# Attention and routed experts on eight cores: rows of maxima through the sync engine's queue, pair 0 placed head by head, the last store in two pieces

## The diff under test

The sync engine issues the DMAs of the rows of maxima, in its own order of work, where ScalarE issued each behind its copy. The placements of pair 0 are issued for head 0 first and then for head 1; head 0 has a semaphore of its own. Step 0 waits for head 0 alone, the tiles of maxima of head 1 for the stacks of head 1, and the first step of head 1 for the rest. The second output store is split into one store for each of its two tiles.

```diff
         def stacks_placed(pair):
-            return s_kq[pair % STACKS], 16 * 8 * placed_before(pair)
+            return s_kq[pair % STACKS], 16 * (8 * placed_before(pair) - 4 * in_first_head(pair))
         def second_stacks_placed(pair):
-            return s_lo1[pair % STACKS], 16 * 2 * placed_before(pair)
+            return s_lo1[pair % STACKS], 16 * (2 * placed_before(pair) - in_first_head(pair))
+        FIRST_HEAD = 16 * 5
...
-            place_q_high(0)
-            place_k_high(0)
-            place_q_low(0)
-            place_k_low(0)
-            place_k_high(1)
+            def place_row(pair, h):
+                sp.wait_ge(s_mr, ROWS_AT[pair, h] + 1)
+                sp.dma_start(q_max[HEAD:HEAD + 1, pair % STACKS, h, :], mrow[:, pair % 2, h, :]).then_inc(s_row[h], 16)
+
+            for h in range(2):
+                place_q_high(0, [h])
+                place_k_high(0, [h])
+                place_q_low(0, [h])
+                place_k_low(0, [h])
+            place_k_high(1, [0])
+            place_row(0, 0)
+            place_k_high(1, [1])
             place_q_high(1)
             place_q_low(1)
             place_k_low(1)
             for g in range(TOTAL):
                 use = through_bank7(g)
+                if use and use[0] == "rows":
+                    place_row(use[1], use[2])
...
                 if a == 0:
                     sp.wait_ge(s_cb, EXPERTS)
+                    sp.dma_start(out[:, 0:HT, :], xb[:, 0:HT, :]).then_inc(s_out[0], 16)
                 else:
-                    sp.wait_ge(s_last, HT)
-                sp.dma_start(out[:, HT * a:HT * (a + 1), :], xb[:, HT * a:HT * (a + 1), :]).then_inc(s_out[a], 16)
+                    for t in range(HT):
+                        sp.wait_ge(s_last, t + 1)
+                        sp.dma_start(out[:, HT + t, :], xb[:, HT + t, :]).then_inc(s_out[1], 16)
...
-                if g == FIRST_USE[pair]:
+                if g == 0:
+                    pe.wait_ge(s_first, FIRST_HEAD)
+                if g == FIRST_USE[pair, 1 if pair == 0 else 0]:
+                    pe.wait_ge(*stacks_placed(pair))
                     pe.wait_ge(*second_stacks_placed(pair))
...
                 nc.scalar.activation(mrow[:, pair % 2, h, :], psum[0:QT, 7, 0:P], ACT.Copy,
                                      bias=HEADROOM / SCALE, scale=-1.0).then_inc(s_mr, 1)
-                act.wait_ge(s_mr, i + 1)
-                act.dma_start(q_max[HEAD:HEAD + 1, pair % STACKS, h, :], mrow[:, pair % 2, h, :]).then_inc(s_row[h], 16)
```

More of the change, by code:

```diff
@@ L293, in build_program @@
         s_mx, s_red = sem("max_scores_ready"), sem("tile_max_done")
+        s_first = sem("first_head_placed")
         s_mt, s_mr = sem("max_transposed"), sem("max_rows_ready")
@@ L350, in placed_before, with in_first_head @@
             return pair // STACKS + 1
+        def in_first_head(pair):
+            return 1 if pair % STACKS == 0 else 0
         def stacks_placed(pair):
-            return s_kq[pair % STACKS], 16 * 8 * placed_before(pair)
+            return s_kq[pair % STACKS], 16 * (8 * placed_before(pair) - 4 * in_first_head(pair))
         def second_stacks_placed(pair):
-            return s_lo1[pair % STACKS], 16 * 2 * placed_before(pair)
+            return s_lo1[pair % STACKS], 16 * (2 * placed_before(pair) - in_first_head(pair))
+        FIRST_HEAD = 16 * 5
         def proj_bank(i):
@@ L393, in sync_program, with stack_signal, place_k_high, place_k_low @@
                 sp.dma_start(b2_sb[r:r + EXPERTS, :], dram["b2"]).then_inc(s_small, 16)
-            def place_k_high(pair):
+            def stack_signal(pair, h):
+                return s_first if (pair, h) == (0, 0) else s_kq[pair % STACKS]
+            def place_k_high(pair, heads=range(2)):
                 b = pair % STACKS
                 sp.wait_ge(s_phi, PROJ_AT[pair, "k1"] + 1)
-                for h in range(2):
+                for h in heads:
                     r = slice(h * HEAD, (h + 1) * HEAD)
-                    sp.dma_start(k_stack[0:HEAD, b, h, :], k_nat[r, pair % 2, 0, :]).then_inc(s_kq[b], 16)
-                    sp.dma_start(k_stack[HEAD:P, b, h, :], k_nat[r, pair % 2, 0, :]).then_inc(s_kq[b], 16)
-            def place_k_low(pair):
+                    for half in range(2):
+                        sp.dma_start(k_stack[half * HEAD:(half + 1) * HEAD, b, h, :],
+                                     k_nat[r, pair % 2, 0, :]).then_inc(stack_signal(pair, h), 16)
+            def place_k_low(pair, heads=range(2)):
                 b = pair % STACKS
@@ L408, in place_k_low, with place_q_high, place_q_low @@
                 sp.wait_ge(*low_done((pair, "k1")))
[L409 to L413, removed]
+                for h in heads:
+                    sp.dma_start(k_one[0:HEAD, b, h, :], k_nat[h * HEAD:(h + 1) * HEAD, pair % 2, 1, :]
+                                 ).then_inc(s_first if (pair, h) == (0, 0) else s_lo1[b], 16)
+            def place_q_high(pair, heads=range(2)):
                 b = pair % STACKS
                 sp.wait_ge(s_phi, PROJ_AT[pair, "q"] + 1)
-                for h in range(2):
+                for h in heads:
                     high = q_nat[h * HEAD:(h + 1) * HEAD, pair % 2, 0, :].unsqueeze(1).to_broadcast([HEAD, 2, QUERIES])
-                    sp.dma_start(q_both[0:HEAD, b, h, :, :], high).then_inc(s_kq[b], 16)
-            def place_q_low(pair):
+                    sp.dma_start(q_both[0:HEAD, b, h, :, :], high).then_inc(stack_signal(pair, h), 16)
+            def place_q_low(pair, heads=range(2)):
                 b = pair % STACKS
                 sp.wait_ge(*low_done((pair, "q")))
-                for h in range(2):
-                    sp.dma_start(q_stack[HEAD:P, b, h, :],
-                                 q_nat[h * HEAD:(h + 1) * HEAD, pair % 2, 1, :]).then_inc(s_kq[b], 16)
-            place_q_high(0)
-            place_k_high(0)
-            place_q_low(0)
-            place_k_low(0)
-            place_k_high(1)
+                for h in heads:
+                    sp.dma_start(q_stack[HEAD:P, b, h, :], q_nat[h * HEAD:(h + 1) * HEAD, pair % 2, 1, :]
+                                 ).then_inc(stack_signal(pair, h), 16)
+            def place_row(pair, h):
[9 more added lines that the diff above has]
+            place_k_high(1, [1])
             place_q_high(1)
@@ L457, in sync_program @@
                     sp.wait_ge(s_cb, EXPERTS)
+                    sp.dma_start(out[:, 0:HT, :], xb[:, 0:HT, :]).then_inc(s_out[0], 16)
                 else:
-                    sp.wait_ge(s_last, HT)
-                sp.dma_start(out[:, HT * a:HT * (a + 1), :], xb[:, HT * a:HT * (a + 1), :]).then_inc(s_out[a], 16)
-            for a in range(2):
-                sp.wait_ge(s_out[a], 16)
+                    for t in range(HT):
+                        sp.wait_ge(s_last, t + 1)
+                        sp.dma_start(out[:, HT + t, :], xb[:, HT + t, :]).then_inc(s_out[1], 16)
+            sp.wait_ge(s_out[0], 16)
+            sp.wait_ge(s_out[1], 16 * HT)
         def project(pe, what):
@@ L842, in projection_high @@
                     act.wait_ge(*stacks_placed(pair - 2))
+                if pair == 2:
+                    act.wait_ge(s_first, FIRST_HEAD)
                 if (pair, piece) == (2, "k0"):
@@ L1124, in projection_low @@
                     return
+                if pair == 2:
+                    dve.wait_ge(s_first, FIRST_HEAD)
                 if pair >= 2:
```

## The program it belongs to

```python
def attn(x, Wq, bq, Wk, bk, Wv, bv, Wo, bo, gamma, beta):      # 16 heads of 64
    q, k, v = (einsum('bsd,dhk->bshk', x, W) + b for W, b in ((Wq, bq), (Wk, bk), (Wv, bv)))
    scores = einsum('bqhk,bshk->bhqs', q, k) * 64 ** -0.5
    ctx = einsum('bhqs,bshk->bqhk', softmax(scores, -1), v)
    y = x + einsum('bqhk,hkd->bqd', ctx, Wo) + bo
    return layernorm(y, eps=1e-3) * gamma + beta

def ffn(x, W1, b1, W2, b2, Wr, br):                            # 8 experts, the best 2 are used
    routed = renormalised top 2 of softmax(x @ Wr + br)
    h = relu(einsum('bsd,edh->ebsh', x, W1) + b1)
    return einsum('bse,ebsd->bsd', routed, einsum('ebsh,ehd->ebsd', h, W2) + b2)

x = x + attn(layernorm(x), ...)      # x: 4 x 1024 x 128, float32
x = x + ffn(layernorm(x), ...)
```

## The kernel as it stood

| | |
|---|---|
| median of 3 runs | 234.41 us (233.97 to 234.56) |
| profiled execution | 235.09 us, span of its slowest core (core 0) 233.5 us |
| spans of cores 1 to 7 | 231.5 to 232.7 us |
| granted TensorE clock | 0.999 to 1.000 on every core |
| TensorE products (PE) busy | 225.3 us, 97% |
| VectorE (DVE), GpSimd (POOL) busy | 175.1 us, 174.1 us, 75% each |
| ScalarE (ACT) busy | 146.8 us, 63% |
| placements of 128 KB, issue to landing | 2.4 us (median) |

### One profiled run, no edit

The page is one execution under the profiler, slowest core; times in us unless marked ns, Lnnn a source line. Parts: engine busy times, 40 slices in busy tenths (PEclk is TensorE's granted clock), DMA queues, the critical chain, the costliest instruction groups (busy, mean ns, idle before and its releaser), DMA issues.

```text
span 233.5 us, 8464 instructions; the slowest of 8 cores (231.5 to 233.5 us)
## 1 busy us (share of the span) xinstructions
PE 225.3 (97%) x3046; PEld 167.7 (72%) x3046; DVE 175.1 (75%) x316; ACT 146.8 (63%) x223; POOL 174.1 (75%) x140
## 2 busy tenths in 40 slices
PE   6988889999999999999999999999999999999995
PEld 6922456566666756666675667689999989899995
DVE  2879659778888788888888889974768758856433
ACT  3276575676576666766857667466636467676771
POOL 5479789997667878496784968896993776976662
PEclk9999999999999999999999999999999999999999
DMA  4965744525507333560610350000000000000000
GB/s 123 257 200 139 169 106 114 182 70 136 182 3 173 90 128 70 135 180 6 163 42 1 75 135 3 0 3 3 3 3 3 4 3 3 0 3 28 3 3 22
DMA packets 11063, 17.32 MB, mean 74 GB/s; under 512 B 2040, under 2 KB 6160, under 8 KB 11024
## 3 DMA queue, kind: packets, MB, share of 16 engines
q1 hardware_dynamic: 10896, 16.77, 27.4%
q10 hardware_dynamic: 128, 0.02, 0.1%
HBM read 7.06 MB, written 0.26 MB: 31 GB/s over the span
## 4 chain that ended last, share of the span: by engine, by line
PE 87%; DVE 4%; SPq 2%; issue 2%; DMA 2%; ACT 1%; DVEq 0%; POOL 0%; POOLq 0%; ACTq 0%
PE psum L557 12%; PE psum L553 12%; PE psum L519 10%; PE psum L596 7%; PE psum L594 7%; PE psum L598 7%; PE psum L495 4%; PE psum L767 2%; PE psum L769 2%; PE psum L744 2%; PE psum L768 2%; PE psum L740 2%; PE psum L741 2%; PE psum L481 2%; PE psum L532 2%
## 5 line engine op out<-in xcount | busy, mean ns | idle before, releaser
L1053 POOL TENSOR_TENSOR probs_lo<-probs 128x1024 f16<-128x1024 f32 x48 | 97.0, 2032 | 31.1 <-ACT probs L899 30.1
L1139 DVE TENSOR_REDUCE mcol<-psum 128x1 f32<-128x1024 f32 x64 | 77.4, 1220 | 11.6 <-PE psum L519 11.3
L899 ACT ACTIVATE probs<-psum 128x1024 f32<-128x1024 f32 x64 | 65.5, 1025 | 31.0 <-PE psum L553 27.3
L594 PE MATMUL psum<-v_ext,probs 128*128 128x65 f16 x512 | 53.7, 193 | 0.0
L596 PE MATMUL psum<-v_ext,probs 128*128 128x64 f16 x512 | 53.7, 195 | 0.0
L598 PE MATMUL psum<-v_ext,probs_lo 128*128 128x65 f16 x512 | 53.5, 191 | 0.0
L594 PEld LDWEIGHTS psum<-v_ext,probs 128*128 128x128 bf16 x512 | 47.8, 97 | 5.7
L596 PEld LDWEIGHTS psum<-v_ext,probs 128*128 128x128 bf16 x512 | 47.6, 97 | 5.5
L598 PEld LDWEIGHTS psum<-v_ext,probs_lo 128*128 128x128 f16 x512 | 47.6, 99 | 0.0
L557 PE MATMUL psum<-q_both,k_stack 128*128 128x512 f16 (+1 forms) x160 | 38.1, 336 | 0.8 <-DMA k_one<-k_nat 0.8
L1071 POOL TENSOR_TENSOR h_lo<-h 128x256 f16<-128x256 f32 x49 | 31.1, 647 | 10.1 <-ACT h L937 9.4
(11 more groups left out here) (124 smaller groups left out, 424.9 us busy)
## 6 DMA issues: line engine op xcount, KB each, us to landing
stage<-late SPq DMA_DIRECT2D x9, 512.0 KB, 5.3
k_stack<-k_nat SPq DMA_DIRECT2D x32, 128.0 KB, 2.4
q_both<-q_nat SPq DMA_DIRECT2D x16, 128.0 KB, 2.4
k_one<-k_nat SPq DMA_DIRECT2D x16, 128.0 KB, 2.4
stage<-w_rest SPq DMA_DIRECT2D x3, 384.0 KB, 7.9
q_both<-q_nat SPq DMA_DIRECT2D x16, 64.0 KB, 2.0
xb<-x SPq DMA_DIRECT2D x2, 256.0 KB, 3.5
stage<-w_first SPq DMA_DIRECT2D x3, 128.0 KB, 4.6
```

What stands on the lines that cost most here:

```text
L594: pe.matmul(o, ph, v[:, 0:HEAD + 1], start=(kt == 0 and t == 0), stop=False, skip_group_check=True)
L899: nc.scalar.activation(probs[:, g % RING, :], unit_banks(("scores", g)).rearrange("p a b -> p (a b)"), ACT.Exp, scale=SCALE).then_inc(s_ex ...
L1053: nc.gpsimd.tensor_tensor(probs_lo[:, g % RING, :], p, high_half(p), ALU.subtract).then_inc(s_lop, 1)
L1139: nc.vector.reduce_max(mcol[:, pair % 2, h, t:t + 1], unit_banks(("max", m)), AX.XY).then_inc(s_red, 1)
```

## Forecast, written ahead of the run

TensorE, busy for 97% of the span, was taken to bound the kernel; 234.4 - 0.5 - 0.6 - 0.1 = 233.2 us, or 233.8 for a core with only the smaller wait. Forecast 233.3 us, range 232.6 to 234.3.

## Measured

Slower: a run takes 0.87% more time than it did.

The kernel became slower: 236.74 us (median of 6 runs, 236.07 to 237.04) against 234.55 us for the kernel before in the same measurement; ratio 1.0087, 95% interval 1.0066 to 1.0109. The profiled execution took 237.04 us, its slowest core (core 2) had a span of 235.4 us.

A forecast was written before the change was run, and what follows sets the result against it.

The forecast's parts named there:

- Head 0 lands early, so the first wait goes: Start of step 0, core 0: TensorE's 0.8 us wait for pair 0's low key half goes, head 0 landing by 20.
- The row is issued near 21.3 us and lands at 23.5 to 24 us: Step 0's second product: guarded by the row of maxima, it could otherwise start at 23.5 us instead of 24.45.
- The prediction's own counter case: Sync queue: the 1.91 us issue holds the row until near 25.5 us, giving 234.7 us; slower had chance 0.06.
- the term counted as 0.5 us won: Step 0, core 0: 0.5 of TensorE's 0.8 us first wait won, the row of maxima then guarding the second product.
- Nearly all of the second wait goes, 0.6 us: Later key piece, core 0: without ScalarE's row issues, 0.6 of TensorE's 0.7 us wait for VectorE's low half goes.
- Two stores at the end gain 0.1 us at most: Tail: first store starts 0.3 us earlier, each costs a 0.35 us issue, second awaits last sum; 0.1 us at most.

## Afterwards

### Why the prediction was wrong

It forecast 233.3 us, 1.1 us faster; the kernel took 236.74 us, 2.2 us slower (ratio 1.0087).

**The main cause.** The row of maxima of head 0, now in the sync engine's list behind pair 1's first two placements, comes too late. On the slowest core it was ready at 20.73 us and issued only at 23.35 us, since the placement ahead of it took 2.32 us to issue instead of 0.6 us. TensorE waited 1.6 us for it and started its next product 1.8 us late. Four cores lost 1.45 to 1.78 us there, a fifth 0.9 us, and two lost nothing. Core 4 did not wait for the row: its held-up issue (1.97 us) was a placement of head 1 of pair 0, for which TensorE stood idle 1.1 us; its granted clock was then 0.50, the lower level of 1.2 GHz, from 21.8 to 25.2 us, which cost another 1.1 us. (A wait of 1.6 us on core 2 left the clock at 1.00; why core 4's fell is not shown.) With the row two issues earlier and all else of the change kept, no core waited, and the ratio to the kernel before was 1.0027 instead of 1.0087. That was on another chip; on cores 0 to 3, which ran at full clock in both cases, the slowest span rose by 1.1 us instead of 2.3 us. With the rows issued by ScalarE again, the placements were held up as before (1.31 to 2.32 us), and no core waited for a row.

**Step by step.**

- "Head 0 lands early, so the first wait goes": right for that wait, which only the slowest core had; its step 0 began at 24.02 us, and the slowest core's now at 23.00 us. Not foreseen: head 1's placements now go last, and on core 4 TensorE waited 1.1 us for one of them.
- "The row is issued near 21.3 us and lands at 23.5 to 24 us": this step failed. It took the long issue of 1.91 us in the sync queue before, seen at 21.12 us, for something that would not meet the row. But all eight cores of the kernel before had such an issue there, of 1.35 to 1.91 us from 20.5 us on, in pair 1's first placements, and two of these were put ahead of the row. The row was issued at 21.1 and 21.6 us on two cores and at 22.3 to 23.4 us on six. The prediction's own counter case (the long issue stays, the row lands near 25.5 us) is what happened on the slowest core, with the landing at 25.07 us; a slower kernel was given a chance of 6 in 100, and the 234.7 us left out the losses that follow. So the term counted as 0.5 us won was 1.6 us of new waiting.
- "Nearly all of the second wait goes, 0.6 us": right. The wait of 0.5 us (0.7 us on one core) for VectorE's half of a key piece is absent on all eight cores, and back on all when ScalarE issues the rows again.
- "Two stores at the end gain 0.1 us at most": wrong in sign. The tail grew from 2.4 to 3.2 or 3.3 us. The cause is less the second piece than where its issue stands: with the store still in two pieces but the sync engine's list 32 records shorter, the tail was 2.46 to 2.50 us; with the store whole it was 2.44 to 2.52 us. In the changed kernel a pause of 0.38 us falls just ahead of the last issue, and its landing takes 1.9 to 2.0 us instead of 1.6 us.
- Not foreseen at all: 0.6 us in a stretch at 178 to 188 us that the change does not touch, and 0.5 us in two others. Three added waits on VectorE shift its instructions, so that a pause of 0.40 us falls between a reciprocal and the context product that TensorE waits for. Taking these waits out brought the stretch from 8.70 us and more back to 8.1 us on every core; putting three idle waits into the kernel before lengthened it to 8.7 us there and made that kernel slower by a ratio of 1.0031 (1.0015 to 1.0046). In the same way ScalarE's list, shorter without its issues, moves a pause of 0.33 us onto a copy at about 135 us, for 0.2 to 0.3 us; where the other 0.3 us come from stays open.

**The account.** On the slowest core, 1.8 us for the row, 0.8 us of tail, 0.6 us of VectorE's pause and 0.5 us in the two other stretches stand against 0.5 us from ScalarE and 0.2 us of smaller gains: from the first tile of maxima to the end it takes 3.0 us longer than the same core before. The slowest core before had itself lost 1.0 us at step 0 that no other core had, so 2.0 us show between the two profiled spans (235.4 and 233.5 us) and 2.2 us between the medians. With the row earlier, the store whole and VectorE's waits out, the kernel took 234.14 us against 234.50 us (ratio 0.9984, 0.9968 to 0.9999): 0.4 us won instead of 1.1 us. The 0.6 us forecast from ScalarE was there (0.5 to 0.6 us), but about as much was lost again in the two other stretches; the first wait was one core's alone; and the store gave nothing.

### What to carry to other kernels

A DMA that an engine is waiting for should not stand in an in-order list behind bulk transfers that nobody waits for yet; here it was the issue of the bulk transfer (2.32 us), ahead of its data, that held the row up. Before moving work between queues, look in the trace of every core for the longest issue in the target queue near that place, and take it as what will happen and not as an exception: here the trace before had it on all eight cores. A second engine's queue, or a place ahead of the bulk transfers, kept the row clear of it. And when a stage changes that the edit does not touch, subtract the starts of the same instructions in both traces, and see whether one engine pauses at a fixed count of its own records.

### What was not expected of the hardware

- **Pauses at a fixed count of instructions.** VectorE pauses for 0.31 to 0.45 us at records 187, 443 and 571 of its list, the sync engine for 0.38 us at record 204 (0.44 us at 76), ScalarE for 0.32 to 0.34 us at 315 and 571. They are multiples of 128 apart and stay at these counts in all eight kernels, whatever instruction stands there; where the engine is still at work on an earlier instruction, they do not show. The trace shows transfers of instructions of 8192 bytes on one queue. The Trainium skill, "Runtime: NRT & Kernel Launch", section "Instruction fetch mechanics", says that an engine's instructions are refilled in blocks of 16 KiB, 256 instructions, and that crossing a boundary is mostly hidden. By these figures 8192 bytes are 128 instructions, an estimate that fits the distance of the pauses. Here the pauses of these engines come at multiples of half that, and 0.40 us of one was worth 0.6 us of the kernel; the runs decide.
- **A held-up issue beside a fetch of instructions.** In the changed kernel one transfer of 16384 bytes of instructions starts between 17 and 22 us on each core. On the six cores where an issue of the sync engine is held up (1.71 to 2.32 us instead of 0.6 us), it ends 0.37 to 0.40 us after that transfer does; on the slowest core the transfer runs from 21.03 to 22.89 us and the issue ends at 23.26 us. The queues of that core between 20.3 and 23.3 us (packets, MB, share; then size and median landing):

```profile
q8 instruction: 1, 0.02, 3.9%
...
k_stack<-k_nat SPq DMA_DIRECT2D x2, 128.0 KB, 4.1
```

  The placements land 4.1 us after their issue there, against 2.3 us over the whole kernel. On the other two cores the transfer took 0.9 and 1.1 us, and the row was not held up. In the kernel before, all eight cores have such an issue, and it ends 0.33 to 0.39 us after the transfer. But a transfer under way is not enough: with the row two issues earlier it took 0.9 to 1.6 us on every core, and no issue near it took more than 0.76 us; the row's own issue took 0.69 us, beside a transfer or not. That the fetch causes the hold-up is thus an inference from these times; no run moved the fetch alone, and what decides which issue is held stays open.
- **The other queue did not stand behind it.** With ScalarE issuing the rows beside the same placements, no core waited for a row. The runs do not tell whether that is the queue or only ScalarE's own list of instructions. It agrees with the Trainium skill, "DMA: Bandwidth & Descriptors", section "Queues, rings and completion order", by which the sync engine and ScalarE own separate rings on the same DMA engines.
